# Cross-attention and ternary feed-forward block: opening, first layer norm, end of attention and last rounding rearranged, and the turn of the maxima put ahead of the projection

### What does this kernel compute?

```python
# x (32, 128, 512), ctx (32, 128, 128), all float32
q  = layernorm(x)                        # 16 heads of 32, in 4 groups
s  = q_head @ ctx_group.T / sqrt(32)     # (b, 4, 4, 128, 128)
o  = softmax(s) @ ctx_group              # ctx is key and value
x1 = x + o @ Wc.T + bc

def bit_linear(x, w, b):
    gx = max(|x|, per row);  xq = round(x * 127 / gx) * gx / 127
    gw = mean(|w|);          wq = clip(round(w / gw), -1, 1) * gw
    return xq @ wq.T + b

z = layernorm(x1)
h = silu(bit_linear(z, gate_w, gate_b)) * bit_linear(z, val_w, val_b)   # 2048 wide
y = x1 + bit_linear(h, out_w, out_b)
```

### What was edited?

In the opening VectorE normalizes the first tile in place of GpSimd, with its first steps interleaved with the statistics of the second tile; there are 8 filler matmuls fewer after the first scores, the 6 after the turn of the projection's weights are gone with the wait ahead of them, and the turns and splits of the weights are in another order on TensorE, ScalarE and VectorE; GpSimd splits the first queries ahead of the first maxima. In every attention step `turn_m` stands ahead of `project`; in step 30 the projection is cut in halves around the shifted scores. The last projection stands behind five products up in place of two, with the first product of tile 1 ahead of it, and VectorE's work there is in the matching order. Products up wait for a semaphore of their own weights alone. The last tile's first half is rounded on VectorE in place of ScalarE and GpSimd.

```diff
         scored, maxed, m_turned, m_placed = sem("scored"), sem("maxed"), sem("m_turned"), sem("m_placed")
+        high_rounded = sem("high_rounded")
         high_ready, split_ready = sem("high_ready"), sem("split_ready")
...
         w_used, tot_ready, tot_spread, gamma_step, gamma_ready = (sem(n) for n in ("w_used", "tot_ready", "tot_spread", "gamma_step", "gamma_ready"))
-        w_rounded, tern_ready, w_turned = sem("w_rounded"), sem("tern_ready"), sem("w_turned")
+        w_rounded, tern_ready, w_turned, w_up_turned = (sem(n) for n in ("w_rounded", "tern_ready", "w_turned", "w_up_turned"))
         means_ready, step_x_ready, step_h_ready = sem("means_ready"), sem("step_x_ready"), sem("step_h_ready")
...
                 sp.dma_start_transpose(up[:, :, chunk * P:(chunk + 1) * P],
-                                       tern[:, 0:2, :].rearrange("p m n -> p (m n)")).then_inc(w_turned, 16)
+                                       tern[:, 0:2, :].rearrange("p m n -> p (m n)")).then_inc(w_up_turned, 16)
                 sp.dma_start_transpose(w_down[:, chunk, :].rearrange("p (r n) -> p r n", n=P), tern[:, 2, :]).then_inc(w_turned, 16)
...
             straight(31, 32, second_pass)
-            straight(1, 2, turn_x)
+            straight(1, 3, turn_x)
             sp.wait_ge(wc_done, TILES)
             sp.dma_start(bo[:], b_out.unsqueeze(0).to_broadcast([P, D])).then_inc(bo_in, 16)
-            straight(2, 3, turn_x)
             straight(0, 34, step2)
...
             def unround(t):
-                if t.there():
+                if t.there() and t.n < TILES - 1:
                     wait(pool, h_placed[0], t.n * 16)
...
-            straight(0, 3, ln)
+            pool.wait_ge(var_ready, 1)
+            pool.tensor_tensor(rstd[:, 0:1], var_eps[:, 0:1], minus_half[:], ALU.pow).then_inc(rstd_ready, 1)
+            straight(1, 3, ln)
+            straight(0, 1, split)
             straight(0, 1, low_m)
-            straight(0, 1, split)
             straight(1, 2, low_m)
...
                 act.wait_ge(w_rounded, chunk * 3 + 3)
-                wait(act, w_turned, chunk * 32)
+                wait(act, w_up_turned, chunk * 16)
+                wait(act, w_turned, chunk * 16)
                 act.activation(tern[:], w_in[:, t.half, :, :], ACT.Sign, bias=-ROUND).then_inc(tern_ready, 1)
...
                                wc_in[:, r, :].rearrange("p (g h d) -> p h g d", g=GROUPS, h=PER_GROUP), ACT.Copy).then_inc(wc_permuted, 1)
+            high_wc(0)
             straight(2, 3, place_k)
             straight(2, 3, place_q)
-            high_wc(0)
+            low_wc(0)
             high_wc(1)
-            low_wc(0)
-            low_wc(1)
             straight(0, 1, exps)
             high_wc(3)
+            low_wc(1)
             low_wc(3)
...
                     wait(act, h_placed[1], t.n * 16)
-                    act.wait_ge(hr_ready, t.n * 2 + 2)
+                    act.wait_ge(hr_ready, t.n * 2 + (2 if t.n < TILES - 1 else 1))
                     half_h = h[t.half][:, 2:4, :].rearrange("p c n -> p (c n)")
...
                 silu(t.ahead(1), 0)
-                round_h(t, 0)
+                if t.n < TILES - 1:
+                    round_h(t, 0)
                 round_h(t, 1)
...
-            def project(t):
+            def project(t, first=0, last_hd=PER_GROUP):
                 if t.there():
...
                     pe.wait_ge(k_placed, min(t.n + 5, TILES))
-                    for hd in range(PER_GROUP):
+                    for hd in range(first, last_hd):
                         part = slice(hd * P, (hd + 1) * P)
...
                         last = pe.matmul(Y[:], oL[:, t.half, part], wcH[:, hd, :], start=False, stop=(hd == PER_GROUP - 1))
-                    last.then_inc(wc_done, 1)
+                    if last_hd == PER_GROUP:
+                        last.then_inc(wc_done, 1)
...
                 between(t)
+                turn_m(t.ahead(1))
                 project(t.ahead(-2))
-                turn_m(t.ahead(1))
...
             def turn_wc(hd):
-                pe.wait_ge(wc_permuted, KD)
+                if hd == 0:
+                    pe.wait_ge(wc_permuted, KD)
                 if hd == 1:
...
             straight(0, 1, turn_k)
-            keep_awake(O, 5)
-            for _ in range(4):
-                for g in range(GROUPS):
-                    pe.matmul(SS[:, g, 0:P], ones_r[rows(g), :], ones_r[rows(g), :], start=True, stop=True)
+            keep_awake(O, 8)
             straight(0, 1, turn_q)
...
             straight(1, 2, turn_q)
-            keep_awake(DEN, 15)
+            keep_awake(DEN, 7)
             pe.wait_ge(maxed, 1)
             straight(1, 2, scores)
-            straight(0, 1, turn_m)
+            turn_wc(0)
             pe.wait_ge(k_placed, 2)
...
             straight(2, 3, turn_q)
-            turn_wc(0)
+            straight(0, 1, turn_m)
+            less_high_wc(0)
             turn_wc(1)
-            less_high_wc(0)
-            less_high_wc(1)
+            turn_wc(2)
             straight(0, 1, turned_scores)
...
             straight(1, 2, turn_m)
-            turn_wc(2)
+            less_high_wc(1)
+            less_high_wc(2)
             turn_wc(3)
-            less_high_wc(2)
-            pe.wait_ge(wc_placed[0], 2)
-            keep_awake(Y, 6)
...
             straight(16, 17, lambda t: step(t, spread_totals))
-            straight(17, 32, step)
+            straight(17, 30, step)
+            def parted_step(t):
+                scores(t.ahead(1))
+                values(t.ahead(-1))
+                project(t.ahead(-2), 0, 2)
+                turned_scores(t)
+                less_maxima(t)
+                project(t.ahead(-2), 2, PER_GROUP)
+                turn_m(t.ahead(1))
+            straight(30, 31, parted_step)
+            straight(31, 32, step)
...
             straight(30, 31, project)
-            pe.wait_ge(w_turned, 32 * WCHUNKS // 2)
+            pe.wait_ge(w_up_turned, 16 * WCHUNKS // 2)
             straight(0, 1, lambda t: up(t, 0))
...
             straight(0, 1, lambda t: up(t, 1))
-            straight(31, 32, project)
-            pe.wait_ge(w_turned, 32 * WCHUNKS)
+            pe.wait_ge(w_up_turned, 16 * WCHUNKS)
             pe.wait_ge(m_placed, TILES)
...
             straight(0, 1, lambda t: up(t, 3))
+            straight(1, 2, lambda t: up(t, 0))
+            straight(31, 32, project)
+            for u in range(1, 4):
+                straight(1, 2, lambda t: up(t, u))
+            pe.wait_ge(w_turned, 16 * WCHUNKS)
             pe.wait_ge(x_done, TILES)
             pe.wait_ge(o_scaled, TILES)
-            straight(0, 33, step2)
+            straight(1, 33, step2)
...
                     dve.tensor_scalar(var_eps[:, t.half:t.half + 1], mean_var[:, t.half, 1:2], LN_EPS, None, ALU.add).then_inc(var_ready, 1)
+            def first_ln():
+                dve.wait_ge(x_in[0], 16)
+                dve.bn_stats(stats[:, 0, :], X[:, 0, :]).then_inc(ln_step, 1)
+                dve.wait_ge(ln_step, 1)
+                dve.bn_aggr(mean_var[:, 0, :], stats[:, 0, :]).then_inc(ln_step, 1)
+                dve.wait_ge(ln_step, 2)
+                dve.tensor_scalar(var_eps[:, 0:1], mean_var[:, 0, 1:2], LN_EPS, None, ALU.add).then_inc(var_ready, 1)
+                dve.wait_ge(x_in[1], 16)
+                dve.bn_stats(stats[:, 1, :], X[:, 1, :]).then_inc(ln_step, 1)
+                dve.wait_ge(rstd_ready, 1)
+                dve.tensor_scalar(xn[:, 0, :].rearrange("p (h g d) -> p g h d", h=PER_GROUP, g=GROUPS),
+                                  X[:, 0, :].rearrange("p (g h d) -> p g h d", g=GROUPS, h=PER_GROUP),
+                                  mean_var[:, 0, 0:1], rstd[:, 0:1], ALU.subtract, ALU.mult).then_inc(xn_ready, 1)
+                dve.wait_ge(ln_step, 3)
+                dve.bn_aggr(mean_var[:, 1, :], stats[:, 1, :]).then_inc(ln_step, 1)
+                dve.wait_ge(ln_step, 4)
+                dve.tensor_scalar(var_eps[:, 1:2], mean_var[:, 1, 1:2], LN_EPS, None, ALU.add).then_inc(var_ready, 1)
...
-            straight(0, 3, ln_stats)
+            first_ln()
+            straight(2, 3, ln_stats)
             straight(0, 1, maxima)
...
             straight(0, 1, place_m)
+            high_wc(2)
+            straight(1, 2, place_m)
+            low_wc(2)
             straight(4, 5, ln_stats)
-            straight(1, 2, place_m)
-            high_wc(2)
-            low_wc(2)
...
+            def round_high(t):
+                half_h = h[t.half][:, 0:2, :].rearrange("p c n -> p (c n)")
+                dve.wait_ge(hquant_ready, t.n + 1)
+                dve.wait_ge(h_placed[0], t.n * 16)
+                dve.tensor_scalar(half_h, half_h, quant_h[:, t.n % 4:t.n % 4 + 1], ROUND, ALU.mult, ALU.add).then_inc(high_rounded, 1)
+                dve.wait_ge(high_rounded, 1)
+                dve.tensor_scalar(hq[:, 0:1024], half_h, -ROUND, None, ALU.add).then_inc(hq_ready[0], 1)
             def finish(t):
...
```

(12 more changed lines are left out.)

### Where does the old version spend its time?

The page is one execution under the profiler, slowest core; times in us unless marked ns, Lnnn a source line. Parts: engine busy times, 40 slices in busy tenths (PEclk is TensorE's granted clock), DMA queues, the critical chain, the costliest instruction groups (busy, mean ns, idle before and its releaser), DMA issues.

```text
span 609.4 us, 12270 instructions
## 1 busy us (share of the span) xinstructions
PE 598.1 (98%) x4264; PEld 321.2 (53%) x4264; DVE 527.5 (87%) x872; ACT 428.8 (70%) x589; POOL 484.5 (80%) x554
## 2 busy tenths in 40 slices
PE   8899999999999999999999999999999999999997
PEld 8566666666666666564444444444444444444443
DVE  4788888888888888768999999999999999999981
ACT  3766666667888888886777776867667867676732
POOL 5588888888888888857898888888878887878670
PEclk9999999999999999999999999999999999999999
DMA  8355545453999997642352534434334443634244
GB/s 287 97 176 157 150 161 153 136 157 113 216 225 249 222 235 192 145 91 45 69 105 64 119 70 112 87 78 90 93 73 110 88 96 79 104 73 110 63 101 120
DMA packets 157164, 77.87 MB, mean 128 GB/s; under 512 B 114352, under 2 KB 138928, under 8 KB 157104
## 3 DMA queue, kind: packets, MB, share of 16 engines
q1 hardware_dynamic: 156816, 76.97, 53.5%
q10 hardware_dynamic: 288, 0.13, 0.1%
HBM read 41.42 MB, written 8.39 MB: 82 GB/s over the span
## 4 chain that ended last, share of the span: by engine, by line
PE 89%; DVE 6%; issue 2%; ACT 1%; POOL 1%; DMA 1%; SPq 0%; POOLq 0%; DVEq 0%
PE SS L840 21%; PE TD L840 11%; PE Y L851 8%; PE O L851 8%; PE Y L728 6%; PE SS L676 6%; PE O L710 5%; PE Y L730 5%; PE SS L687 5%; PE Y L729 5%; PE TD L718 4%; PE TD L665 2%; DVE peak_c L1042 1%; DVE PT L1035 1%; DVE w_in L1035 1%
## 5 line engine op out<-in xcount | busy, mean ns | idle before, releaser
L424 POOL TENSOR_TENSOR h<-PT,w_in 128x1024 f32<-128x1024 f32 x64 | 151.3, 2365 | 14.2 <-ACT PT L587 10.2
L840 PE MATMUL SS<-w_up,xqT 128*128 128x512 bf16 x688 | 157.2, 379 | 0.8 <-DVE PT L1035 0.8
L587 ACT ACTIVATE PT<-PT 128x1024 f32<-128x1024 f32 x64 | 67.7, 1057 | 71.1 <-DVE PT L1035 71.1
L840 PEld LDWEIGHTS SS<-w_up,xqT 128*128 128x128 bf16 x688 | 67.1, 98 | 82.5 <-DVE PT L1035 1.7
L593 ACT ACTIVATE h<-h,quant_h 128x1024 f32<-128x1024 f32 x64 | 70.0, 1142 | 20.6 <-DVE quant_h L1058 20.6
L840 PE MATMUL TD<-w_up,xqT 128*128 128x512 bf16 x336 | 79.4, 379 | 0.9 <-DVE w_in L1035 0.7
L1042 DVE TENSOR_REDUCE peak_c<-h 128x1 f32<-128x1024 f32 x64 | 77.6, 1213 | 2.3 <-POOL h L424 2.1
L896 DVE TENSOR_REDUCE m<-SS 128x16 f32<-128x2048 f32 x32 | 73.3, 2290 | 7.1 <-PE SS L676 5.2
L491 ACT ACTIVATE PT<-SS 128x2048 f32<-128x2048 f32 x32 | 60.2, 1882 | 17.9 <-PE SS L693 17.9
L431 POOL TENSOR_SCALAR w_in<-h 128x1024 bf16<-128x1024 f32 x32 | 33.4, 1043 | 46.0 <-ACT h L593 46.0
L1035 DVE SCALAR_TENSOR_TENSOR PT<-SS,step_x,b_up 128x1024 f32<-128x1024 f32 x43 | 54.9, 1278 | 6.0 <-PE SS L840 5.9
(11 more groups left out here) (135 smaller groups left out, 1223.3 us busy)
## 6 DMA issues: line engine op xcount, KB each, us to landing
X<-in_x SPq DMA_DIRECT2D x32, 256.0 KB, 4.2
w_in<-in_L_ffn_gate_w SPq DMA_DIRECT2D x32, 256.0 KB, 2.9
w_in<-in_L_ffn_val_w SPq DMA_DIRECT2D x32, 256.0 KB, 3.4
w_in<-in_L_ffn_out_w SPq DMA_DIRECT2D x32, 256.0 KB, 3.9
out<-y_out SPq DMA_DIRECT2D x32, 256.0 KB, 2.3
v_in<-in_ctx SPq DMA_DIRECT2D x32, 64.0 KB, 3.8
k_side<-in_ctx SPq DMA_DIRECT2D x30, 64.0 KB, 4.4
X<-in_L_xattn_Wc SPq DMA_DIRECT2D x1, 1024.0 KB, 7.5
```

The costliest lines, as they stand in the source:

```text
L424: pool.tensor_tensor(h[t.half][:, part, :], gate[:, part, :], val[:, part, :], ALU.mult).then_inc(h_ready, 1)
L587: act.activation(part, part, ACT.Silu).then_inc(silu_done, 1)
L840: last = pe.matmul(pairs[n % 3][:, c, :], xqT[:, t.half, k * P:(k + 1) * P], w_up[:, part, k, columns], start=(k == 0), stop=(k == KD - 1))
```

### How fast was the old version?

| | |
|---|---|
| median of three runs | 612.99 us |
| profiled execution, its time | 611.2 us |
| its span in the profile | 609.4 us |
| PE (TensorE) busy | 598.1 us, 98% |
| DVE (VectorE) busy | 527.5 us, 87% |
| POOL (GpSimd) busy | 484.5 us, 80% |
| ACT (ScalarE) busy | 428.8 us, 70% |
| chain that ended last | PE 89%, DVE 6%, issue 2%, ACT, POOL and DMA 1% each |
| granted TensorE clock | 9 tenths or more in all 40 slices |

### What was predicted before the run?

TensorE, busy for 98% of the span, was taken to bound the kernel. Opening 3.4, end of attention 0.6, first products up 1.1 and last tile 0.8 sum to 5.9 us of 613.0, giving 607.1 us, range 604.5 to 610.0.

### Faster or slower?

New time over old: 0.9919, so faster.

The changed kernel takes 608.17 us, the median of eight executions (605.99 to 608.75), against 612.92 us for eight of the kernel before: a ratio of 0.9919, with a 95% interval of 0.9905 to 0.9932, so 4.75 us less. The granted clock has to be known to read these times. In 15 of 23 later executions of the kernel before, in which it was recorded, its mean was 0.996 or 0.997 (612.8 us and more), in the others 0.999 or 1.0 (611.1 to 611.5 us); for the changed kernel it was 0.997 in five of eight (607.86 to 608.75 us) and 1.0 in three (605.99, 606.52 and 606.84 us). At the whole clock the medians differ by 4.8 us (611.3 and 606.5), at the lowered one by 4.5 us (613.1 and 608.6).

What follows compares the result with a forecast made beforehand.

Steps and rivals of the forecast that it cites:

- The opening: From the start to the early scores: fewer fillers and the first norm on VectorE save 3.4 us together.
- the first norm on VectorE: In the opening: normalizing the first tile on VectorE gives an estimated 0.5 us.
- The second term: In the opening: eight of fifteen fillers fewer after the first scores are 1.8 us, of which 1.6 us is open.
- every later step follows TensorE: After the opening: the 3.4 us saved there carries through to all later steps.
- The third term: In the opening: the six later fillers, 1.34 us, go whole, as their weights are split earlier.
- The turn of the maxima ahead of the projection: In the attention steps: the new order moves work and removes none, so no gain was counted.
- The feared loss: Attention steps: GpSimd's low parts of the maxima slip, about 30 steps wait 0.3 us each, 9 us, 616 us; slower: 0.05.
- The end of attention: At the end of attention: half a projection covers TensorE's wait of 0.59 us for the maxima, a gain of 0.6 us.
- The first products up: Around the first products up: VectorE gets its third product up about 2.9 us earlier, so TensorE's waits shrink by 1.1 us.
- The last tile: Ahead of the last products: two roundings on two engines shorten TensorE's wait of 0.98 us, a gain of 0.8 us.
- the four terms: Opening 3.4, end of attention 0.6, first products up 1.1 and last tile 0.8 us, together 5.9 us.

### Why was the prediction right on the whole, and where it was wrong?

The forecast was 607.1 us, with a range of 604.5 to 610.0 us, and the kernel took 608.17. The main cause of the gain is the opening. With the old opening put back alone the kernel took 609.6 us, against 608.17 with the new one and 612.92 before the change; at the same whole clock it is 609.5 against 606.5 us, 3.0 of the 4.8 us gained, of which 0.63 us is a stall of VectorE that no part of the change aimed at. Its scores of the fourth tile started at 29.83 us in place of 27.91. That TensorE bounds the kernel held: in the traces, what TensorE gained or lost in one stretch was carried to the next.

**The opening was forecast at 3.4 us and is worth 1.7 to 1.9 us at the fourth scores.** Three terms made it up.

The first, the first norm on VectorE, was put at a gain of 0.5 us without a row to show it, and lost 0.36: the first scores start at 8.81 us in place of 8.45. The normalized tile is ready by about 6.3 us (5.77 + 0.55), but eight filler matmuls stand ahead of its turn in TensorE's program, where there were five and 16 short ones. They take 0.214 us for each of their 16 records, about double the 0.112 us of the later fillers, and hold TensorE to 7.34 us. The step that failed is to count an earlier input as a gain without looking at what TensorE still has to do ahead of it. Fewer fillers are no cure: with three in place of eight the turn started at 6.32 us, but the first scores ran for 1.86 us in place of 1.17, and the second scores came 0.33 us later. When TensorE reaches its full rate differs between executions: in the kernel with the old last rounding, which has the same opening, the same 16 records took 2.44 us and the first scores started at 7.94 us. The Trainium skill, TensorE: Matmul & The Clock Gate, Part 1, says that the point at which the clock rises varies from run to run of one kernel. The starts of 7.94 and 8.81 us agree, though the granted clock in the windows reads 1.00 throughout.

The second term is eight fillers fewer ahead of the second scores, forecast at 1.6 us. From the first to the second scores it takes 3.58 us in place of 5.04, so 1.46 us are gained, as forecast. But they do not last: from the second scores to the first shifted scores it takes 4.88 us in place of 4.13, a loss of 0.75. The shifted scores wait 0.98 us for VectorE's second maxima, these wait for TensorE to turn the first ones, and the change put that turn behind the turn of a weight tile and of the third tile's rows, so that it starts at 14.54 us, hardly ahead of the 14.59 before. The step that failed is "every later step follows TensorE": here the next step followed VectorE. That the turn right behind the second scores, at about 13.5 us, would save some of this follows from these rows; no run tried it.

The third term, the last six fillers at 1.34 us, held: from the first shifted scores to the third scores it takes 3.28 us in place of 4.67, so 1.39 us less, although TensorE now waits 0.91 us there for the first exponentials. The sum is -0.36 + 1.46 - 0.75 + 1.39 = 1.74 us.

The prediction also took TensorE to be nearly without a gap from the third tile's scores on. Its longest gap in the whole trace of before stands there, 1.82 us ahead of the fourth scores, for the exponentials, and the change left it as it was (1.81 us).

**The turn of the maxima ahead of the projection was forecast to move work and remove none; it gives 0.8 us.** With the turn put back alone behind the projection, TensorE took 212.18 us from the fifth tile's scores to the last, with it ahead 211.37: 0.03 us in each of 27 steps. In the rows of before, the turn comes between projection and scores, where it costs about 0.12 us (last projecting matmul to scores 0.43 us, without it 0.31); between the shifted scores and the projection it costs 0.07 us (0.43 against 0.36). That makes 0.05 us, and the steps of the changed kernel do not all get it: most take 7.79 to 7.84 us where nearly all took 7.84 or 7.85. A full TensorE has not only its matmuls' sum but the joints between kinds of them. The feared loss did not come: GpSimd had the low part ready at 159.27 us, some 0.3 us ahead of its turn.

**The end of attention was forecast at a gain of 0.6 us; the stretch from the last scores to the last denominators lost 0.94 us.** The wait of 0.59 us for the maxima is covered, as foreseen, but by a half projection of about 1.5 us, and the wait had room for 0.59. The shifted scores were thus 0.9 us later than they could be, and from them hangs ScalarE's chain: exponentials, high part of the output, roundings and signs of the weights, which runs without a gap worth naming to the last exponentials, started at 261.43 us. TensorE then waited 0.40 and 0.55 us for exponentials and 0.23 us for GpSimd. With this step left whole the wait came back, at 0.70 us, the stretch took 14.79 us in place of 15.61, and the kernel took 605.83 us, less than with the whole change. The step that failed is to count a covered wait as a gain without asking what is delayed by the work that covers it.

**The first products up were forecast at 1.1 us and gave 1.16 in the trace.** VectorE got its third product up at 273.55 us in place of 276.35 and so could work ahead of TensorE. With the old order put back alone the stretch took 29.04 us, exactly as before the change, in place of 27.88, with waits of 0.70, 0.31 and 0.18 us.

**The last tile was forecast at 0.8 us and gave 0.88 in the trace.** With the old rounding put back alone, TensorE's wait ahead of the last products was 1.01 us again, and the stretch 8.08 us in place of 7.17. VectorE takes 0.76 and 0.70 us for the two roundings of 1,024 elements, ScalarE about 1.1 and GpSimd 1.04, and two engines work side by side. The Trainium skill, VectorE: DVE Perf Modes, The perf-mode tier table, has VectorE take `tensor_scalar` on fp32 data in SBUF at twice the base rate, and a reduction at the base rate. The trace agrees that it is the faster, though by less than twice: 0.76 us here and 1.22 us for VectorE's maximum over as many elements of the same tensor. In the times at the whole clock, the old order of the products up costs 0.7 us and the old rounding 0.3, less than the traces have.

**The sum.** The traces give 1.74 - 0.94 + 1.16 + 0.88 = 2.84 us for the four terms, where 5.9 us was forecast. Alone they would have given 613.0 - 2.84 = 610.2 us, outside the range. The turn of the maxima adds 0.80 us, and 0.63 us is the stall of one VectorE instruction, 2.27 us in place of 0.21, that both traces with the old opening have and none of the six with the new one; together 4.27 us. That the time fell into the range is in part luck: two terms, opening and end of attention, were far too high, and two gains that the prediction did not have made up for half of it. The half clock from 28 us on puts 1.56 us on the profiled execution of the changed kernel; without it the two spans differ by 4.26 us. The medians differ by 4.75 us. What is left, 0.5 us, was not settled, but the start of the opening alone moves by more: in the five traces with this opening as it stands the fourth scores start between 27.03 and 28.02 us, and 27.91 is one of the late ones. By these traces the opening is worth 1.6 to 2.8 us.

### What carries over to other kernels?

Work moved into a wait has to fit it: compare its length with the idle time and follow what hangs from the instruction behind it, here a ScalarE chain over a whole step. Before you count an earlier start as a gain, follow it to the next wait for another engine: of 1.10 us at the second scores 0.35 were left at the next wait, because a turn that another engine needed had been moved back. Fillers that keep TensorE awake belong to its in-order program; price them by rows of the same stretch, and don't take them out where real matmuls would then run at the slow rate. On a full TensorE try the order of unlike matmuls too: a transpose moved to another joint gave 0.03 us a step for nothing.

### What did the runs show of the hardware that was not expected?

- The granted clock can fall to half in the middle of a kernel after a gap of TensorE of only 1.8 us. In the changed kernel it was 0.50 from 28 to 31 us, behind a gap of 1.81 us, and so it was in the kernel with the old order of the products up (0.52 and 0.50, behind 1.82 us); in the other six traces, with a gap of the same length, it didn't fall. A mean clock of 0.996 or 0.997 against 1.0 marks the executions with a lowered clock, and their times are 1.3 to 2.2 us longer in five kernels and 0.5 us in that with three fillers.
- At the start, the same 16 filler records took 3.62 us in one execution and 2.44 us in another, which moved the first scores between 8.81 and 7.94 us.
- A VectorE instruction on 128x2 elements took 2.27 us (and 2.29 us in the kernel with the old opening) where it takes 0.21 us otherwise, at the same place of the program, at about 443 us. In both traces a GpSimd instruction of 2.35 us on 128x1024 elements had started 0.1 us before it, and it ended within 0.03 us of that one. In the changed kernel it started 0.16 us ahead of the GpSimd instruction and took 0.22 us. In the same trace it took 0.67 us at 284.72 us, and again ended, at 285.39 us, right behind a GpSimd instruction (284.33 + 1.04 = 285.37 us). So in these traces this instruction is held until the GpSimd instruction that started ahead of it ends, and a tenth of a microsecond decides over 2 us of VectorE's time. Not every VectorE instruction is held so: one on 128x1 elements at 442.93 us took 0.14 us in the middle of the GpSimd one.
